# A two-layer block on one core: the mix of six chunks summed on TensorE, a sixth tile list, split ScalarE steps, new orders

**Profile.** The page is one execution under the profiler, slowest core; times in us unless marked ns, Lnnn a source line. Parts: engine busy times, 40 slices in busy tenths (PEclk is TensorE's granted clock), DMA queues, the critical chain, the costliest instruction groups (busy, mean ns, idle before and its releaser), DMA issues.

```text
span 280.0 us, 6216 instructions
## 1 busy us (share of the span) xinstructions
PE 183.1 (65%) x1451; PEld 173.1 (62%) x1451; DVE 154.4 (55%) x686; ACT 162.4 (58%) x646; POOL 169.9 (61%) x191
## 2 busy tenths in 40 slices
PE   0236635977697769999709999999799538810000
PEld 0225634876587769898709999989798438710000
DVE  5899999279899937149300000000684946796630
ACT  3332732686678756776506677667689538952320
POOL 6046674057888888777777777770486727563120
PEclk9999995599999989999977999999999876975555
DMA  5804745344375554777547777667686776532210
GB/s 121 347 14 113 186 115 150 94 125 123 84 212 157 147 162 119 205 188 206 157 113 216 220 206 231 195 207 224 197 271 187 223 222 177 145 99 81 56 45 11
DMA packets 37373, 44.44 MB, mean 159 GB/s; under 512 B 5603, under 2 KB 25323, under 8 KB 37083
## 3 DMA queue, kind: packets, MB, share of 16 engines
q1 hardware_dynamic: 33019, 35.16, 45.7%
q0 software_dynamic: 4320, 8.89, 9.0%
HBM read 31.99 MB, written 12.04 MB: 157 GB/s over the span
## 4 chain that ended last, share of the span: by engine, by line
PE 22%; DVE 18%; DMA 17%; POOL 12%; issue 11%; ACT 9%; SPq 6%; POOLq 0%; ACTq 0%; DVEq 0%
PE bank_z L573 9%; DMA xs<-slots_in 9%; PE bank_y L582 8%; POOL slots_in L373 6%; ACT gt L454 4%; DVE h L656 4%; POOL answers L382 3%; SPq L234 2%; PE bank_x L565 2%; POOL rs_a L392 2%; DMA yg<-answers 2%; DMA slots_in<-blank 2%; DMA out<-o_sb 2%; DMA slots_in<-xw,slots 1%; SPq L292 1%
## 5 line engine op out<-in xcount | busy, mean ns | idle before, releaser
L573 PE MATMUL bank_z<-xT_sb,w_now 128*128 128x128 f32 x568 | 84.5, 295 | 6.6 <-ACT xT_sb L447 6.4
L382 POOL DMA_INDIRECT answers<-y_sb,xs x71 | 69.6, 980 | 20.2 <-issue 15.2
L582 PE MATMUL bank_y<-w,gt 128*128 x568 | 80.4, 287 | 1.8 <-ACT gt L454 1.8
L454 ACT ACTIVATE gt<-bank_z,w_now 128x128 f32<-128x128 f32 x284 | 80.8, 375 | 0.0
L573 PEld LDWEIGHTS bank_z<-xT_sb,w_now 128*128 128x128 f32 x568 | 74.6, 205 | 9.1 <-ACT xT_sb L447 8.4
L373 POOL DMA_INDIRECT slots_in<-xw,slots x64 | 64.1, 1002 | 21.0 <-issue 16.6
L582 PEld LDWEIGHTS bank_y<-w,gt 128*128 128x128 f32 x568 | 72.7, 200 | 3.3 <-issue 2.4
L447 ACT ACTIVATE xT_sb<-bank_x 128x128 f32<-128x128 f32 x71 | 19.7, 277 | 48.6 <-PE bank_x L565 47.2
L866 DVE SCALAR_TENSOR_TENSOR z<-yg,wts,xw 128x128 f32<-128x128 f32 x32 | 9.9, 350 | 53.7 <-DMA yg<-answers 42.6
L402 POOL TENSOR_TENSOR rs_d<-ve_d,power 128x4 f32<-128x4 f32 x17 | 17.8, 1046 | 35.2 <-ACT sqz L470 19.5
L565 PE MATMUL bank_x<-ident,xs 128*128 128x128 f32 x71 | 20.9, 294 | 19.4 <-DMA xs<-slots_in 19.4
(11 more groups left out here) (122 smaller groups left out, 228.1 us busy)
## 6 DMA issues: line engine op xcount, KB each, us to landing
w_now<-in_w1b SPq DMA_DIRECT2D x71, 258.0 KB
xs<-slots_in SPq DMA_DIRECT2D x71, 64.5 KB
yg<-answers SPq DMA_DIRECT2D x16, 256.0 KB, 3.8
xb<-in_w2n SPq DMA_DIRECT2D x2, 1024.0 KB, 8.4
out<-o_sb SPq DMA_DIRECT2D x16, 128.0 KB, 1.9
x_sb<-in_xT SPq DMA_DIRECT2D x3, 512.0 KB, 7.2
answers<-y_sb,xs POOLq DMA_INDIRECT x71
slots_in<-xw,slots POOLq DMA_INDIRECT x64, 3.0
```

What stands on the lines that cost most here:

```text
L382: pool.indirect_dma_start(out=y_dram, out_offset=bass.IndirectOffsetOnAxis(ap=xs[n % XR][:].bitcast(i32)[:, D:D + 1], axis=0), in_=y_sb[n ...
L454: last = act.activation(gt[n % 2][:, cols], bank_z[n % 2][:, cols], ACT.Gelu, bias=w1_now[n % WR][:, FF + c:FF + c + 1])
L573: last = pe.matmul(bank_z[n % 2][:, cols], w1_now[n % WR][:, cols], xT_sb[n % 2][:], start=True, stop=True)
L582: pe.matmul(yb, gt[n % 2][:, c * P:(c + 1) * P], w2[:, bass.ds(e + c * P, P)], start=(c == 0), stop=False)
```

**Starting point.**

| what | value |
|---|---|
| median of three runs | 281.25 us (281.23 to 283.19) |
| the profiled execution | 281.75 us, span 280.0 us |
| mean granted TensorE clock | 0.884 |
| busy: PE, DVE, ACT, POOL | 183.1, 154.4, 162.4, 169.9 us |

**Reference program.**

```python
out = irfft(rfft(x, 2S) * rfft(k, 2S))[:S]         # k: p * beta * q**t, summed over two states; q = 1 - p*a
x = layernorm(x + silu(out + x * omega))
logits = x @ router_w.T + router_b
topk_vals, topk_idx = top_k(logits, 2); topk_w = softmax(topk_vals)
for e in range(8):
    y = gelu(x @ w1[e].T + b1[e]) @ w2[e].T + b2[e]     # 128 -> 512 -> 128
    out += y * topk_w_of(e)
x2 = layernorm(out + x) * ln_w + ln_b
x = layernorm(x + x2)
```

**Patch.** For the first six chunks the mix is three matmuls summed in PSUM, against diagonal matrices that ScalarE makes once; tanh and `s` read the bank, and the addition of x moves to TensorE as a further matmul into the bank of `s`. A sixth list covers slots 33 to 40. An expert's region has 64 tiles instead of 33, so that the expert follows from the row number by a shift, and each tile needs one register load on SyncE and on TensorE instead of two on SyncE. The tails are cleared one at a time at fixed slots. ScalarE's chunk step is taken apart in four, each with a slot of its own. The w1 ring goes from 4 to 5, the output ring from 2 to 4. 14 matmuls whose result isn't used stand ahead of the loop. All slot orders differ.

```diff
-CAP = NT + 1
-SPARE = E * CAP
-PHASE = [2, 3, 4, 5, 6]
+CAP = 2 * NT
+SPARE = E * CAP - E
+PHASE = [2, 3, 4, 5, 6, 7]
-XR, WR, YR, GR = 37, 4, 33, 4
+XR, WR, YR, GR, OR = 37, 5, 33, 4, 4
-S_AT = {6: 2, 7: 3, 8: 6, 9: 7, 10: 9, 11: 11, 12: 13, 13: 16, 14: 16, 15: 21}
-C_AT = {4: 3, 5: 6, 6: 10, 7: 14, 8: 18, 9: 21, 10: 25}
+S_AT = {6: 1, 7: 2, 8: 4, 9: 6, 10: 9, 11: 11, 12: 15, 13: 20, 14: 20, 15: 25}
+Q_AT = {6: 1, 7: 2, 8: 5, 9: 6, 10: 9, 11: 10, 12: 16, 13: 20, 14: 22, 15: 25}
+H_AT = {8: 0, 9: 2, 10: 4, 11: 5, 12: 8, 13: 12, 14: 12, 15: 19}
+T_AT = {7: 1, 8: 4, 9: 4, 10: 4, 11: 9, 12: 11, 13: 12, 14: 17, 15: 22}
+X_AT = {5: 2, 6: 4, 7: 5, 8: 7, 9: 10, 10: 12, 11: 17, 12: 22, 13: 23, 14: 26, 15: 30}
+C_AT = {4: 1, 5: 5, 6: 10, 7: 15, 8: 23, 9: 28, 10: 29}
-TURN = {2: [0, 1], 3: [2, 3, 4, 5], 4: [6, 7]}
+TURN = {1: [0, 1], 2: [2, 3], 3: [4, 5], 4: [6, 7]}
+HEAD = 6
+WARM0 = 14
-Y_AT = [52, 52, 55, 57, 58, 58, 61, 63, 64, 64, 65, 65, 67, 69]
-Z_AT = [54, 56, 57, 60, 62, 63, 64, 64, 65, 68, 69, 70]
-O_AT = {0: 61, 1: 61, 2: 61, 3: 65, 4: 65, 5: 65, 6: 68, 7: 68, 8: 68}
+Y_AT = [53, 53, 54, 55, 55, 55, 62, 63, 63, 65, 66, 66, 66, 67, 67, 70]
+Z_AT = [54, 55, 57, 58, 60, 61, 63, 65, 66, 68, 69, 70]
+R_AT = [58, 59, 61, 62, 64, 65, 67, 68, 70]
+T0_AT = [27, 28, 31, 31, 32, 33, 33, 34]
+O_AT = {0: 60, 1: 60, 2: 63, 3: 65, 4: 66, 5: 67, 6: 68, 7: 68, 8: 68, 9: 70}
-EARLY = {16: [0], 17: [1], 40: [2], 42: [3], 44: [4], 45: [5], 47: [6], 58: [7]}
+EARLY = {16: [0], 18: [1], 20: [2], 23: [3], 25: [4, 5], 30: [6, 7], 33: [8, 9], 35: [10], 36: [11], 42: [12], 44: [13, 14], 45: [15], 47: [16], 48: [17], 51: [18], 58: [19, 20]}
...
         # SyncE: load_w, load_x
+                at[n], = load_value(ENG.SP, entry(p, n), NROWS - P, "rows of a tile, counted on the chip")
+                own_w = expert_of(at[n]) * WS          # at[n] >> XBITS
-                own_w, = load_value(ENG.SP, entry(p, n, 1), (E - 1) * WS, ...)
-                at, = load_value(ENG.SP, entry(p, n, 0), NROWS - P, "rows of a tile, counted on the chip")
...
         # ScalarE, ahead of the chunks
+            for k, by in ((2, om[:, 0:1]), (0, cf[:, 0:1]), (1, cf[:, 1:2])):
+                act.activation(mix[k][:], ident[:], ACT.Copy, scale=by).then_inc(mix_ready, 1)
...
         # TensorE
+            def sum_v(a):
+                if a == 0:
+                    pe.wait_ge(mix_ready, 3)
+                pe.wait_ge(h1_ready, a + 1)
+                at_least(pe, s_ready, a - 1)
+                pe.matmul(summed(a), mix[2][:], x_sb[:, a * CH:(a + 1) * CH], start=True, stop=False)
+                pe.matmul(summed(a), mix[0][:], h[a % 2][:, 0, :], start=False, stop=False)
+                pe.wait_ge(h2_ready, a + 1)
+                pe.matmul(summed(a), mix[1][:], h[a % 2][:, 1, :], start=False, stop=True).then_inc(vp_ready, 1)
...
                 for i in range(2):                     # turn_s
+                    if a < HEAD:
+                        pe.matmul(tiles_s[a % 2][:, i, 1:SW], x_sb[:, a * CH + i * P:a * CH + (i + 1) * P], cr[:],
+                                  start=True, stop=False)
...
         # VectorE, mix_s
+                if a < HEAD:
+                    dve.scalar_tensor_tensor(s[a % 2][:], th[a % 2][:], 1.0, summed(a), ALU.add, ALU.mult)\
+                        .then_inc(s_ready, 1)
+                    return
```

More of the change, by code:

```diff
@@ L28 @@
 MAGIC = 1.5 * 2 ** 23
-CAP = NT + 1
-SPARE = E * CAP
-NROWS = (SPARE + E) * P
+CAP = 2 * NT
+SPARE = E * CAP - E
+NROWS = E * CAP * P
+XBITS = (CAP * P).bit_length() - 1
+assert 1 << XBITS == CAP * P and (E - 1) * CAP + NT + 1 <= SPARE
 W = D + 1
@@ L141, in ema_moe_kernel @@
         t2, p = sb("t2", [P, CH]), sb("p", [P, CH])
+        mix = [sb(f"mix{k}", [P, P]) for k in range(3)]
         sq, ss, rs_a = sb("sq", [P, 2, 2, D + 1]), sb("ss", [P, 2, 2]), sb("rs_a", [P, 2, 2])
@@ L159, in ema_moe_kernel @@
         place_n = sb("place_n", [P, NPH])
-        fits, addr, own = sb("fits", [P, NPH * E]), sb("addr", [P, 1]), sb("own", [P, 1])
+        fits, addr = sb("fits", [P, NPH * E]), sb("addr", [P, 1])
         taken = sb("taken", [P, NPH, E])
@@ L164, in ema_moe_kernel @@
         vv2, dv2, hit2 = sb("vv2", [P, NC * E + 2]), sb("dv2", [P, NC * E + 1]), sb("hit2", [P, NC * E + 2])
-        addr2, own2 = sb("addr2", [P, 1]), sb("own2", [P, 1])
-        lists = sb("lists", [P, NPH + 1, 2], i32)
+        addr2 = sb("addr2", [P, 1])
+        lists = sb("lists", [P, NPH + 1], i32)
         tails = sb("tails", [1, E], i32)
@@ L178, in ema_moe_kernel @@
         w2s = xb[:].rearrange("p t d -> p (t d)")
-        o_sb = [sb(f"o_sb{k}", [P, 2, D]) for k in range(2)]
+        o_sb = [sb(f"o_sb{k}", [P, 2, D]) for k in range(OR)]
         st_d, ve_d = sb("st_d", [P, 2, 6]), [sb(f"ve_d{k}", [P, 4]) for k in range(2)]
@@ L192, in ema_moe_kernel, with summed @@
         tiles_s = [bank_s[k][:, 0:2 * SW].rearrange("p (i w) -> p i w", i=2) for k in range(2)]
+        def summed(a):
+            return (bank_x, bank_y[1])[a % 2][:, 0:CH]
         def turned(e):
-            return (bank_z + bank_y)[e % 4]
+            return (bank_z + bank_y)[e % 3]
         prm_in, row_in, rw_in, b_in = sem("prm_in"), sem("row_in"), sem("rw_in"), sem("b_in")
@@ L203, in ema_moe_kernel @@
         const, setup = sem("const"), sem("setup")
+        mix_ready, vp_ready = sem("mix_ready"), sem("vp_ready")
         pa_tanh, prep, rwc_ps = sem("pa_tanh"), sem("prep"), sem("rwc_ps")
@@ L223, in ema_moe_kernel, with entry, expert_of @@
         zsq_ready, w2_turned, w2_moved = sem("zsq_ready"), sem("w2_turned"), sem("w2_moved")
-        o_ready, o_out = sem("o_ready"), [sem(f"o_out{k}") for k in range(2)]
+        o_ready, o_out = sem("o_ready"), [sem(f"o_out{k}") for k in range(OR)]
         block = ctx.enter_context(nc.Block())
-        def entry(p, n, k):
+        def entry(p, n):
             at = n - START[p] if p < NPH else n
-            return lists[at:at + 1, p, k:k + 1]
+            return lists[at:at + 1, p:p + 1]
+        def expert_of(at):
+            return nc.s_assert_within(at >> XBITS, 0, E - 1, skip_runtime_bounds_check_because="rows lie below E * CAP * P")
         def load_value(engine, ap, top, why):
@@ L274, in rows_wait, with clear_tail @@
                     sp.wait_ge(spare_clear, 16)
[L276 to L281, removed]
+            def clear_tail(e):
+                if e == 0:
+                    sp.wait_ge(tails_ready, 1)
+                end, = load_value(ENG.SP, tails[0:1, e:e + 1], (e + 1) * CAP * P - P,
+                                  "an expert's rows end a tile ahead of the next expert's")
+                sp.dma_start(xs_dram[bass.ds(end, P), :], blank[:, e, :]).then_inc(tail_clear, 16)
+            at = {}
             def load_w(n):
@@ L285, in load_w @@
                 if n == START[p]:
-                    if p == NPH:
-                        clear_tails()
                     sp.wait_ge(list_ready, p + 1)
-                own_w, = load_value(ENG.SP, entry(p, n, 1), (E - 1) * WS,
-                                    "an expert's number, kept to E - 1 by a minimum on the chip")
+                at[n], = load_value(ENG.SP, entry(p, n), NROWS - P, "rows of a tile, counted on the chip")
+                own_w = expert_of(at[n]) * WS
                 at_least(sp, gt_ready, n - WR + 1)
@@ L300, in load_x @@
                     sp.wait_ge(y_out[(n - XR) % SR], 16 * ((n - XR) // SR + 1))
-                sp.dma_start(xs[n % XR][:], xs_dram[bass.ds(at, P), :]).then_inc(xs_in[n % SR], 16)
+                sp.dma_start(xs[n % XR][:], xs_dram[bass.ds(at[n], P), :]).then_inc(xs_in[n % SR], 16)
             done = [0]
@@ L314, in store_o @@
                 sp.wait_ge(o_ready, d + 1)
-                sp.dma_start(out[d * CH:(d + 1) * CH, :].rearrange("(k p) d -> p k d", p=P), o_sb[d % 2][:])\
-                    .then_inc(o_out[d % 2], 16)
-            ahead = 3
+                sp.dma_start(out[d * CH:(d + 1) * CH, :].rearrange("(k p) d -> p k d", p=P), o_sb[d % OR][:])\
+                    .then_inc(o_out[d % OR], 16)
+            ahead = AHEAD
             for n in range(ahead):
@@ L326, in _ @@
                     load_x(n + ahead)
+                for e in range(E):
+                    if T0_AT[e] == n:
+                        clear_tail(e)
                 for d in range(NCH):
@@ L336, in _ @@
                     store_o(d - 2)
-            for k in range(2):
-                sp.wait_ge(o_out[k], 16 * NCH // 2)
+            for k in range(OR):
+                sp.wait_ge(o_out[k], 16 * NCH // OR)
         @block.gpsimd
@@ L410, in scale_h1 @@
                 act.wait_ge(h1_ready, a + 1)
-                if a == 0:
-                    act.wait_ge(prep, 6)
-                at_least(act, t2_ready, a - 1)
+                at_least(act, t2_ready, a - 1 - HEAD)
                 act.activation(t1[a % 2][:], h[a % 2][:, 0, :], ACT.Copy, scale=cf[:, 0:1]).then_inc(t1_ready, 1)
             def tanh_v(a):
```

(122 more changed lines are left out.)

9 lines of the change are left out of this document (5 added, 4 removed).

**Outcome.** The edit saved 7.6% of the run time.

The changed kernel takes 259.26 us against 281.24 us in the same rounds, a ratio of 0.9237 (95% interval 0.9163 to 0.931), 22.0 us less. The profiled execution has a span of 257.6 us against 280.0.

What follows compares the result with a forecast made beforehand. The prediction took the tile loop to bound the kernel from 45 to 241 us; gains of 5 + 8 + 5 + 7 = 25 and some 4 us of clock made 29, for 252 us, range 244 to 264.

Steps and rivals of the forecast that it cites:

- the sum of 29 us: Whole kernel: gains of 5, 8, 5 and 7 us make 25, and some 4 us of clock make 29.
- the tile loop bounds the kernel: From 45 to 241 us: 71 expert tiles on TensorE, about 2.0 us each (143 us of work), the rest chunk steps and waits.
- The head, 5 us: First tile, rows loading at 41.86: spread w2 turns and three VectorE passes fewer for each of six chunks, 5 us earlier.
- The end of the full-tile lists, 8 us: TensorE stands until 146.5 as SyncE clears tails late; sixth list and tails cleared at slots 27 to 34, 8 us less.
- Late rows further on, 5 us: Later xs late three times, first from 169.29; fifth weight buffer and one register load let SyncE run ahead, 5 us less.
- The output ring, 7 us: Store at 225.88 takes 4.37 us, matmuls go on only at 232.01; four output buffers give back 7 us.
- The last 30 us stay: End of the kernel: the last 30 us of closings stay as they are, so no gain there.
- Some 4 us of clock: TensorE's clock, eight matmuls in 2.08 us against 0.95 at full clock: some 4 us added to the gains of 25.
- GpSimd's floor near 249 us: GpSimd limits the gain: 170 us busy plus 32 of issue gaps, from 18.8 gives 221, with 28 of closing near 249.
- The slow case, 295 us: New orders stall in-order queues, clock halves: 21 early answers times 1.3 us, no stall removed, 295 us; slower 0.04.

**Why the prediction was right, and where its sum was not.**

The prediction was 252 us, faster by over 1% with a chance of 0.93. The kernel takes 259.3 us, 22.0 us less than before (ratio 0.9237, 0.9163 to 0.931). The direction and the range hold; the sum of 29 us is 7 too large. The step under it that failed is that the tile loop bounds the kernel, so that each stand of TensorE taken away comes off the time: those in the middle of the loop don't.

The main cause is in GpSimd's queue. It issues scatters and answers one each 1.26 us, almost without room, from 60 to 185 us, and it stands on both sides of that. From its first scatter to its last answer it takes 213.8 us in place of 232.6, which is 18.8 of the 22.4 us of span, and its waits in that stretch other than the issue gap fall from 44.0 to 26.8 us. Ahead of the full stretch the chunk steps reach it earlier: its 45th answer (answer 44) goes out at 174.5 us, not 184.3. Behind it, the orders and rings of the closing hold the last tiles and the closing powers less. In the profiled executions GpSimd's last answer moves with the end: with the closing orders undone it goes out 5.6 us later and the span is 5.7 longer, with the output ring undone 3.1 and 3.1, with the early answers 2.9 and 3.1, with the sums 2.3 and 2.3. The last two gathers are the exception: their 3.2 us lie mostly behind it.

Several edits bring this about. Each undone alone in the changed kernel, the closing orders cost 5.7 us (265.0 us), the output ring 4.0 (263.2), the sums on TensorE 3.4 (262.6) and the further early answers 3.3 (262.5). By the ratios to the kernel before in the same rounds they are 3.5, 4.8, 4.5 and 1.6 us, and for the closing orders and the early answers the interval meets that of the changed kernel, so these two are the less sure. They add up to 16.4 us by the times and 14.4 by the ratios; that such costs add is not shown. The last two gathers, given a slot in the kernel before beside four output buffers, brought 3.2, and earlier steps of chunks 6 to 9 on top of that 3.3 (6.6 by the ratios). What the 14 matmuls ahead of the loop, the fifth weight buffer, the one register load and the order of GpSimd's powers in the changed kernel bring isn't settled. With the powers alone later, on top of ring and gathers, the kernel before took 272.6 us against 273.7, inside the noise.

- *The head, 5 us* (the first tile's rows come earlier by sums on TensorE and spread turns of w2): right. The first tile is turned 3.9 us earlier. Without the sums it is turned at 44.7 instead of 41.6 and the kernel takes 3.4 us more; the spread turns give the small rest at most.
- *The end of the full-tile lists, 8 us* (a sixth list and earlier clearing of the tails take away TensorE's longest stand): the step that failed. The longest stand on tile rows was 8.1 us, and I took it for time of the kernel. In the changed kernel it did not go: the tails, cleared from slot 27 on, hold SyncE 8.9 us for a number that VectorE doesn't have yet, so a stand of 4.9 us lies two tiles ahead of where the old one was, and the loop's lead is 5.0 us at tile 30 and 6.1 at tile 34. And it isn't worth its length: with the clearing moved to slots 34 to 37 both stands are gone, the lead at tile 34 is 14.8 us, tile 40 is turned 6.3 us earlier, and the kernel takes 259.5 us all the same, with GpSimd's last answer at 231.9 us in place of 232.1. At tile 70 only 0.8 of the 6.3 us is left. Whether the sixth list alone gives anything wasn't tried.
- *Late rows further on, 5 us* (a fifth weight buffer and one register load let SyncE load tile rows in time): mis-sized. From tile 34 to tile 64 TensorE waited only 3.0 us for rows in the kernel before and waits 0.6 in the changed one, and the lead grows by 2.1 us, so the mechanism is there for less than half of the 5. Which of the two edits gives it wasn't tried.
- *The output ring, 7 us* (two more output buffers end a stand behind a store): mis-sized. The lead does jump by 10.0 us between tiles 64 and 66, but four buffers alone bring the kernel before to 276.9 us, 3.4 less, and two in the changed kernel cost 4.0. The store was the last to arrive of several things that one slot waited for; the gathers ahead of it in SyncE's order were as late without it. With the closing orders of before put back, tile 66 is turned at 219.3 us in place of 213.5.
- *The last 30 us stay:* failed. From the last tile's copy to the end it was 38.3 us and is 33.9. Two gathers had no slot and stood behind stores, and giving them slots, on top of four buffers, brought 3.2 us.
- *Some 4 us of clock:* not tested by itself. The first matmuls of the loop take 1.16 us for eight instead of 2.07.
- *GpSimd's floor near 249 us* (its busy time, its issue gaps, its start and the closing added up): the right engine, and the right reason why the stands of TensorE don't add up, but the wrong sum. Of the 170 us busy, 6.6 lie ahead of the first scatter and 5.2 behind the last answer, where the start of 18.8 and the closing of 28 count them again; without them its terms give 237. What it left out are GpSimd's waits for other engines, 26.8 us in the changed kernel up to the last answer, of which 14.1 are for copied answers and 7.1 for variances of the closing. So 249 came near the 259 by two errors against each other. Early answers put the last scatter at 144.2 (143 forecast), but the text took them for a price only. With 8 in place of 21, GpSimd stands 5.9 us for ScalarE between 60 and 145 us instead of 0.8, and its answer 44 comes 4.8 us later.
- *The slow case, 295 us* (21 answers of 1.3 us ahead of the last scatters, no stand removed): it didn't come, and its terms don't give its number. 21 times 1.3 is 27.3 us, which makes 309 on top of 281; the 13 answers that are new make 298.

**What to carry to other kernels.**

Find the engine that has no gap for the longest stretch, and count first what it stands outside that stretch; a stand of another engine in the middle, even 8 us on the chain that ended last, may be worth nothing. Where several in-order queues meet at one slot, the wait that the chain names is the last one, and taking it away uncovers the next: price it by the second-latest arrival, not by its length. A step placed ahead of the number it needs holds everything behind it in that queue, so look for it wherever a lead suddenly turns negative. The Trainium skill, "Perfetto Trace Analysis", section "Optimization Strategy", says to look for the gaps between slices on the engine one optimizes for; here that rule paid only with the right engine, GpSimd. A first tile turned 3.1 us later, which also put GpSimd's 45th answer 3.3 us later, cost 3.4 us at the end. Tiles turned 6.3 us earlier in the middle of the loop, with GpSimd's answers as before, gave nothing.

**What the runs showed of the hardware.**

In the kernel before, the first two groups of eight matmuls of the loop took 2.07 us each after TensorE had stood 4.24 us for `s` and 2.44 us for rows, with a granted clock of 0.55 from 40 to 50 us and 0.50, which is 1.2 GHz, from 45 to 50. In the changed kernel, where 14 matmuls whose result isn't used run ahead of the loop, the first group took 1.16 us and the clock of that stretch was 1.00. Further on the changed kernel shows the fall again: after TensorE had stood 5.56 us, the group at 108.16 took 1.71 us where 0.95 is usual, with a granted clock of 0.50 from 107 to 110 us. What these 14 matmuls bring to the kernel's time was not measured.
